# Layer 0's expert gate and up products as three rounded 32-bit products, with layer 1's q, k, v weights loaded into layer 0's buffers

## The chip, the cores and the metric

The kernel runs on one core of one Trainium2 chip. The metric is the device time of the program in microseconds: the median of three runs of each kernel. The engines are PE (TensorE, with PEld for its weight loads), DVE (VectorE), ACT (ScalarE), POOL (GpSimd) and SP (SyncE, which here only issues DMAs).

## The reference

Two layers of gated cross-attention and a mixture of experts, on x of 8 batches x 256 tokens x 256 features and a context of 256 x 192 per batch:

```python
x = x + tanh(g_xattn[0]) * L0_xattn(layernorm(x), ctx)      # 16 heads of 16
x = x + tanh(g_ffn[0])   * L0_ffn(layernorm(x))
x = x + tanh(g_xattn[1]) * L1_xattn(layernorm(x), ctx)      # scores clipped at +-10000
x = x + tanh(g_ffn[1])   * L1_ffn(layernorm(x))             # 8 experts of width 1024, top 2

# L0_ffn: 8 experts of width 128, top 4 of 8 by groups, and one shared expert, all computed densely
g = einsum('nh,ehi->eni', x, Wg)
u = einsum('nh,ehi->eni', x, Wu)
y = einsum('eni,eih->enh', silu(g) * u, Wd)
out = einsum('enh,ne->nh', y, cw) + silu(x @ Wg_s) * (x @ Wu_s) @ Wd_s
```

All is in 32-bit floats. The change concerns `g` and `u` of layer 0.

## The kernel before

One plan, written out by hand, orders everything up to the start of layer 1's FFN. `make_plan` puts named stages at numbered half-steps; a slot `g` is two half-steps, and in each slot PE makes the scores of one pair of heads twice: by query (`scores_by_query`, line 752) for the row maximum on DVE (`maxima`, line 1368), and ten slots later by key (`scores_by_key`, line 773) for the exponentials on ACT (line 1162). Eight slots make one attention unit, that is one batch of one layer; there are 16 units. Every engine walks through the same plan in order, each in its own program, and waits on semaphores for what it needs. The score product of slot `g` waits for the row maximum of slot `g-1`. ACT and DVE handle the stages of half-step `2g` behind their own work of slot `g`, and those of `2g-1` ahead of it.

Layer 0's FFN is woven into these slots with a lag: batch `b` starts at half-step `e = 2*base(0) + 2*LAG + 25 + 20*b`, so ten slots per batch. `stats` and `normal` make the normalized tokens, `turn` (line 728) transposes them on PE into a PSUM bank, ACT copies that bank to `xnT` (line 1139), and `route0` (line 836) makes the router's logits. Then come nine steps of `gate_up` (line 849), the shared expert first, and five half-steps behind each a `down0` (line 859). A step of `gate_up` fills one bank: its left half with the gate product, its right half with the up product, each summed over two halves `k` of the 256 features. ACT takes the tanh of the gate half (line 1195), DVE forms `(tanh + 1) * gate` in `act_t` (line 1508) and `hidden0 = act_t * up` (line 1512), and after `down0` DVE adds the weighted product to x (line 1526). `hidden0` has six buffers, `act_gate` and `act_t` two each.

Three PSUM banks (`banks`) are handed round in the plan's order over all stages that use one (`share_banks`): a stage may open its bank when the stage three uses earlier has released it, and `bank_release` says by which semaphore; for `turn` it is ACT's copy to `xnT`.

SP issues the loads. `load_expert` (lines 467 to 475) brings an expert's gate, up and down weights straight to their places in `w_gate0`, `w_up0` and `w_down0`; from the fourth expert on it waits for the product three experts earlier. `load_attention_weights(1)` (lines 445 to 465) loads layer 1's weights into buffers of their own (`wq[1]`, `wkv[1]`, `wo[1]`) in attention unit 6; DVE scales the q weights (`scale_queries`, line 1751) at half-step `2*base(NB) - 40`, and layer 1's first key product waits for that. Layer 1 also loads bounds for its clip into three buffers `lower` (`load_lower`, line 577). Once layer 0's FFN is over, `w_gate0` and `w_up0` hold layer 1's rows (`wide_rows`, `z_rows`). In layer 1's units DVE clips each pair's exponentials (`clip`, line 1393).

Layer 1's FFN, behind the plan, splits its weights and tokens in two parts, `hi` on ACT and `lo` on DVE, and makes each product as three rounded products hi*hi, hi*lo and lo*hi (lines 1008 and 1024; type `F32R`). The attention scores are rounded products too.

## Time and profile before

| what | value |
|---|---|
| median of 3 runs | 987.04 us (985.17 to 992.9) |
| the profiled execution, its own time | 982.38 us |
| its span, first to last instruction | 980.6 us |
| mean granted TensorE clock | 0.951 of full speed |
| PE busy | 905.1 us, 92% of the span |
| PEld busy | 746.2 us, 76% |
| DVE busy | 740.2 us, 75% |
| ACT busy | 471.6 us, 48% |
| POOL busy | 252.5 us, 26% |
| gate products, line 849 | 288 instructions, 79.6 us busy, first start 108.2, last 537.7 us |
| up products, line 849 | 288 instructions, 77.0 us busy |
| layer 1's FFN, line 1024 | 936 instructions, 264.9 us busy |

The profile is of one execution. Matmuls are pipelined: a busy time of one is from its start to its modelled end, and several overlap, so the pace of PE is read from the starts, not from the mean duration. Idle time of an engine counts only where another waits for what comes behind it. PEclk is the granted TensorE clock as a share of full speed; the trace knows two levels, 1.00 (2.4 GHz) and 0.50 (1.2 GHz), and a stretch shows their mean.

### The profile page before, as it was taken

Reading aid. Unit: us, or ns where it says so; the run is one execution under the profiler, and the core shown is the slowest. Engines: PE = TensorE matmul, PEld = TensorE weight load, DVE = VectorE, ACT = ScalarE, POOL = GpSimd, SP = SyncE. Lnnn points to the kernel's source line nnn. Section 1 sums busy time; section 2 is a strip of 40 time slices with the busy share of each in tenths; the row PEclk is TensorE's granted clock in tenths of the full one; section 3 lists DMA queues with packets and bytes.
Section 4 is the critical chain, followed back from the end, with each engine's and each line's share of the span. In section 5 each row is a group of like instructions: output and inputs, shape, how many; then the busy total and the mean of one; then the engine's idle time right before and its main releaser. Section 6 shows DMA issues by size and latency. Waiting matters only on the chain.

```text
span 980.6 us, 18579 instructions
## 1 busy us (share of the span) xinstructions
PE 905.1 (92%) x6641; PEld 746.2 (76%) x6641; DVE 740.2 (75%) x1516; ACT 471.6 (48%) x835; POOL 252.5 (26%) x385
## 2 busy tenths in 40 slices
PE   7998999999999998999988877899899999999995
PEld 6766677777767766777756554667799999999995
DVE  4555767677676767798887898978868788887783
ACT  2245544444534343344433444443356666666773
POOL 7511011020210000010101113323136566543331
PEclk9999999999999999999999977769799999999998
DMA  6977866146152346474655873342387777777772
GB/s 167 181 147 153 185 184 118 48 80 110 41 78 56 63 83 106 76 154 98 130 115 101 186 210 106 96 125 63 121 266 221 215 217 220 221 220 217 231 249 44
DMA packets 128523, 139.69 MB, mean 142 GB/s; under 512 B 12336, under 2 KB 121160, under 8 KB 128304
## 3 DMA queue, kind: packets, MB, share of 16 engines
q1 hardware_dynamic: 119296, 127.59, 52.5%
q0 software_dynamic: 7488, 10.39, 5.0%
q8 instruction: 53, 0.87, 0.4%
q10 hardware_dynamic: 1648, 0.53, 0.3%
q14 instruction: 38, 0.31, 0.1%
HBM read 108.50 MB, written 29.44 MB: 141 GB/s over the span
## 4 chain that ended last, share of the span: by engine, by line
PE 65%; DVE 18%; issue 5%; DMA 4%; ACT 3%; POOL 2%; SPq 1%; POOLq 0%; DVEq 0%; ACTq 0%
PE bank L1024 11%; PE bank L849 9%; PE by_query L1008 7%; PE by_key L1008 7%; PE bank L859 5%; DVE rowmax L1368 4%; PE value_bank L791 4%; PE by_query L752 3%; DVE probs L1393 3%; PE bank L694 3%; PE bank L738 2%; PE bank L818 2%; PE by_key L773 2%; PE bank L703 2%; DMA lower<-lower 2%
## 5 line engine op out<-in xcount | busy, mean ns | idle before, releaser
L1162 ACT ACTIVATE probs<-by_key 128x1024 f32<-128x1024 f32 x128 | 130.7, 1021 | 99.3 <-PE by_key L773 98.8
L1368 DVE TENSOR_REDUCE rowmax<-by_query 128x4 f32<-128x1024 f32 x128 | 155.6, 1215 | 27.5 <-PE by_query L752 27.5
L1903 POOL TENSOR_SCALAR rstd<-moments 128x2 f32<-128x2 f32 x32 | 10.5, 327 | 490.3 <-DVE moments L1324 490.2
L1970 POOL DMA_INDIRECT out_x<-x,token_i x39 | 68.7, 1763 | 124.3 <-ACT x L1271 94.2
L752 PE MATMUL by_query<-stack_k,stack_q 48*128 48x256 f32 x512 | 67.3, 342 | 25.3 <-DVE rowmax L1368 23.7
L1024 PE MATMUL bank<-w_hi,h_hi 128*128 128x256 f32 x312 | 88.3, 283 | 0.0
L1024 PE MATMUL bank<-w_lo,h_hi 128*128 128x256 f32 x312 | 88.3, 283 | 0.0
L1024 PE MATMUL bank<-w_hi,h_lo 128*128 128x256 f32 x312 | 88.3, 283 | 0.0
L752 PEld LDWEIGHTS by_query<-stack_k,stack_q 48*128 48x128 f32 x512 | 40.3, 194 | 63.0 <-DVE rowmax L1368 35.3
L791 PE MATMUL value_bank<-probs,values 128*32 128x256 f32 x1024 | 76.9, 423 | 10.5 <-DVE probs L1393 10.3
L859 PE MATMUL bank<-w_down,hidden 128*128 128x256 f32 x288 | 79.8, 400 | 3.8 <-DVE summed L1431 1.8
L849 PE MATMUL bank<-xnT,w_gate 128*128 128x256 f32 x288 | 79.6, 400 | 3.1 <-DVE lo L1359 2.4
L1393 DVE SCALAR_TENSOR_TENSOR probs<-probs,lower 128x1024 f32<-128x1024 f32 x64 | 78.0, 1220 | 5.9 <-DMA lower<-lower 5.9
L1195 ACT ACTIVATE act_gate<-bank 128x256 f32<-128x256 f32 x72 | 27.6, 383 | 106.4 <-PE bank L849 106.4
L849 PE MATMUL bank<-xnT,w_up 128*128 128x256 f32 x288 | 77.0, 391 | 0.0
L1526 DVE SCALAR_TENSOR_TENSOR x<-bank,expert_cols,x 128x256 f32<-128x256 f32 x144 | 62.4, 475 | 14.3 <-PE bank L859 14.3
L1957 POOL DMA_INDIRECT xs_in<-rows,token_i x39 | 61.7, 1583 | 32.0 <-DVE token_i L1788 20.4
L849 PEld LDWEIGHTS bank<-xnT,w_gate 128*128 128x128 f32 x288 | 52.9, 194 | 15.6 <-DVE lo L1359 3.4
L1792 DVE TENSOR_TENSOR w_lo<-w,w_hi 128x2048 fp32r<-128x2048 f32 x23 | 52.7, 2292 | 14.7 <-ACT w_hi L1234 14.4
L859 PEld LDWEIGHTS bank<-w_down,hidden 128*128 128x128 f32 x288 | 50.4, 192 | 17.0 <-issue 3.7
L849 PEld LDWEIGHTS bank<-xnT,w_up 128*128 128x128 f32 x288 | 56.8, 197 | 8.4
L1508 DVE SCALAR_TENSOR_TENSOR act_t<-act_gate,bank 128x256 f32<-128x256 f32 x72 | 30.1, 419 | 43.6 <-ACT act_gate L1195 42.8
(267 smaller groups left out, 2257.8 us busy)
## 6 DMA issues: line engine op xcount, KB each, us to landing
w<-in_L_ffn_W SPq DMA_DIRECT2D x46, 1024.0 KB, 7.3
lower<-lower SPq DMA_DIRECT2D x64, 256.0 KB, 5.5
stack_k<-qk SPq DMA_DIRECT2D x96, 128.0 KB, 4.9
stack_q<-qk SPq DMA_DIRECT2D x96, 128.0 KB, 6.7
qk<-hi SPq DMA_DIRECT2D x31, 256.0 KB, 2.4
qk<-lo SPq DMA_DIRECT2D x31, 256.0 KB, 2.7
rows<-w_gate SPq DMA_DIRECT2D x8, 264.0 KB, 4.7
x<-in_x SPq DMA_DIRECT2D x8, 256.0 KB, 6.4
```

Of the source, the lines that this page charges most:

```text
L752: mm = pe.matmul(by_query[:, side, t * S:t * S + S], sq[rows, p, t * P:t * P + P], sk[rows, p, :], start=True, stop=True)
L791: mm = pe.matmul(value_bank[32 * c:32 * c + 32, o:o + S], values[u % 2][:, kt, 4 * j + c, :], probs[(i + c // 2) % 4][:, kt, c % 2, :], st ...
L849: mm = pe.matmul(bank[:, half * S:half * S + S], w[:, k, e, :], turned_of(("ffn0", b))[:, k, :], start=k == 0, stop=k == 1)
L859: mm = pe.matmul(bank[:, t * D:t * D + D], hidden0[i % 6][:, t * P:t * P + P], w_down0[:, e, :], start=True, stop=True)
L1008: mm = pe.matmul(up_bank[pair][:, half * SLOTS:half * SLOTS + SLOTS], wt[:, k, j * P:j * P + P], xt[:, k, :], start=n == 0, stop=n == len( ...
L1024: mm = pe.matmul(bank[:, t * D:t * D + D], ht[:, j, t * P:t * P + P], wt[:, j, :], start=j == 0 and t == 0 and n == 0, stop=j == JH - 1 an ...
L1162: ac.activation(probs[i % 4][:, :, :, :].rearrange("p k h s -> p h k s"), by_key[:, :, :].rearrange("p h (k s) -> p h k s", k=2), ACT.Exp) ...
L1368: dv.tensor_reduce(rowmax[u % 2][:, :, p, :], by_query[:, :, :].rearrange("p h (t s) -> p h t s", t=TT), AX, ALU.max).then_inc(sem.max_don ...
L1393: dv.scalar_tensor_tensor(prob, prob, 1.0, bound, ALU.min, ALU.max).then_inc(sem.clip_done, 1)
L1526: op = dv.scalar_tensor_tensor(xt, bank[:, t * D:t * D + D], expert_cols[b % 2][:, t, e:e + 1], xt, ALU.mult, ALU.add)
L1957: po.indirect_dma_start(xs_in[i % 4][:, t, :], None, xn1_dram[:, :], bass.IndirectOffsetOnAxis(ap=token_i[:, tiles_to(i) + t:tiles_to(i) + ...
L1970: po.indirect_dma_start(out[:, :], bass.IndirectOffsetOnAxis(ap=token_i[:, n:n + 1].bitcast(U32), axis=0), ysb[i % 3][:, t, :], None, comp ...
```

## The change

The tokens of layer 0's FFN and the experts' gate and up weights are each split in `hi` (rounded) and `lo` (the rest), and a gate-and-up step becomes twelve rounded products: for each half and each `k` hi*hi, hi*lo and lo*hi. ACT rounds the turned tokens from the bank to `ffn_hi` behind its copy to `xnT`, DVE subtracts to `ffn_lo`; there is one such pair, so the copy waits for the last product of the batch before. Each expert is split once, in a new stage `split_expert`: two copies on ACT, two subtractions on DVE, ahead of the first batch's step. Raw gate and up weights land in the three `lower` buffers, and a load from the fourth expert on waits for the split three experts earlier. The first batch's products wait for the split, and every batch's for `ffn_lo`; the bank of the FFN's `turn` is released by the subtraction.

To make room, `wq` and `wkv` are one buffer each for both layers: SP loads layer 1's k, q and v weights behind the last store of layer 0's keys, the last store of its queries and the last shift rows, each after a wait for layer 0's last product with the old ones. The scaling of the q weights moves from `2*base(NB) - 40` to `- 20`, layer 1's first key product waits for loads instead, and its value products for the v weights. `hidden0` has four buffers instead of six, `act_t` is gone (DVE works in `act_gate`), and the tanh waits for the hidden product two steps back. The split experts lie where `wide_rows`, `z_rows` and the third `xnT` lie later. A few semaphores of DVE chains are merged into one.

```diff
@@ make_plan
-    at[2 * base(NB) - 40].append(("scale_queries", 1))
+    at[2 * base(NB) - 20].append(("scale_queries", 1))
+        at[e + (5 if n >= 3 else 4) + EXPERTS0_STEP * n // N0].append(("split_expert", n))
@@ bank_release
+    if stage == "turn" and n[0] == "ffn0":
+        return "ffn_lo", n[1] + 1
@@ buffers
-    wq = [sba(f"wq{l}", [P, KC, D]) for l in range(2)]
-    wkv = [sba(f"wkv{l}", [P, 2, 2 * D]) for l in range(2)]
+    wq = [sba("wq", [P, KC, D])] * 2
+    wkv = [sba("wkv", [P, 2, 2 * D])] * 2
-    hidden0 = [sba(f"hidden0_{i}", [P, S]) for i in range(6)]
+    hidden0 = [sba(f"hidden0_{i}", [P, S]) for i in range(4)]
-    act_t = [sba(f"act_t{i}", [P, S]) for i in range(2)]
+    w_gate_hi, w_gate_lo, w_up_hi, w_up_lo = (sbe(name, [P, KC, N0, I0]) for name in
+                                              ("w_gate_hi", "w_gate_lo", "w_up_hi", "w_up_lo"))
+    ffn_hi, ffn_lo = sbe("ffn_hi", [P, KC, S]), sbe("ffn_lo", [P, KC, S])
@@ sync: load_expert, store_keys, store_queries, place_shift, load_lower
             if n >= 3:
-                sp.wait_ge(sem.gu_done, n - 2)
+                sp.wait_ge(sem.w0_lo, n - 2)
...
+            if u == NB - 1:
+                load_keys_weights(1)
...
+            if u == NB - 1:
+                load_query_weights(1)
...
+            if u == NB - 1:
+                load_value_weights()
@@ tensor: kprod, vprod, gate_up
+                pe.wait_ge(sem.key_w_in, 48)
+                pe.wait_ge(sem.attn_w_in, ATTN_W[1] - 16)
...
             if b == 0:
-                pe.wait_ge(expert_in[n % 3], 48 * (n // 3 + 1))
-            pe.wait_ge(sem.xnT_ready, no + 1)
-            for half, w in enumerate((w_gate0, w_up0)):
+                pe.wait_ge(sem.w0_lo, n + 1)
+            pe.wait_ge(sem.ffn_lo, b + 1)
+            for half, (w_hi, w_lo) in enumerate(((w_gate_hi, w_gate_lo), (w_up_hi, w_up_lo))):
                 for k in range(KC):
-                    mm = pe.matmul(bank[:, half * S:half * S + S], w[:, k, e, :], turned_of(("ffn0", b))[:, k, :],
-                                   start=k == 0, stop=k == 1)
+                    hi, lo = w_hi[:, k, e, :], w_lo[:, k, e, :]
+                    for part, (w, xt) in enumerate(((hi, ffn_hi), (hi, ffn_lo), (lo, ffn_hi))):
+                        mm = pe.matmul(bank[:, half * S:half * S + S], w, xt[:, k, :],
+                                       start=k == 0 and part == 0, stop=k == 1 and part == 2)
@@ scalar: turn, split_expert, gate_up
+            if kind == "ffn0":
+                if n:
+                    ac.wait_ge(sem.gu_done, N0 * n)
+                ac.activation(ffn_hi[:, :, :], banks[BANK_OF["turn", norm][0]][:, :].rearrange("p (k s) -> p k s", k=KC),
+                              ACT.Copy).then_inc(sem.ffn_hi, 1)
+
+        def split_expert(n):
+            e = n - 1 if n else E0
+            ac.wait_ge(expert_in[n % 3], 48 * (n // 3 + 1))
+            ac.activation(w_gate_hi[:, :, e, :], raw_gate(n), ACT.Copy)
+            ac.activation(w_up_hi[:, :, e, :], raw_up(n), ACT.Copy).then_inc(sem.w0_hi, 1)
...
-                ac.wait_ge(sem.half_done, i - 1)
+                ac.wait_ge(sem.h_ready, i - 1)
@@ vector: turn, split_expert
+        def turn(norm):
+            kind, n = norm
+            if kind != "ffn0":
+                return
+            dv.wait_ge(sem.ffn_hi, n + 1)
+            dv.tensor_tensor(ffn_lo[:, :, :], banks[BANK_OF["turn", norm][0]][:, :].rearrange("p (k s) -> p k s", k=KC),
+                             ffn_hi[:, :, :].bitcast(F32), ALU.subtract).then_inc(sem.ffn_lo, 1)
+
+        def split_expert(n):
+            e = n - 1 if n else E0
+            dv.wait_ge(sem.w0_hi, n + 1)
+            for hi, lo, raw in ((w_gate_hi, w_gate_lo, raw_gate(n)), (w_up_hi, w_up_lo, raw_up(n))):
+                op = dv.tensor_tensor(lo[:, :, e, :], raw, hi[:, :, e, :].bitcast(F32), ALU.subtract)
+            op.then_inc(sem.w0_lo, 1)
```

## Rows read from the trace of the kernel before

**Rows 1.** Windows: stretch, length, busy PE PEld DVE ACT POOL, PEclk, DMA share, GB/s.

```profile
107.00:152.00 45.00, 43.85 (x300) 33.05 (x300) 31.62 (x80) 20.81 (x42) 5.47 (x17) 1.00 0.68 157
152.00:202.00 50.00, 48.81 (x335) 37.41 (x335) 37.22 (x92) 22.50 (x41) 5.46 (x17) 1.00 0.53 98
202.00:257.00 55.00, 54.31 (x357) 41.76 (x355) 38.90 (x98) 24.04 (x42) 8.76 (x26) 0.97 0.41 73
257.00:313.00 56.00, 53.10 (x349) 39.95 (x350) 38.39 (x98) 23.08 (x46) 5.46 (x17) 0.97 0.32 60
313.00:365.00 52.00, 50.08 (x343) 36.93 (x341) 36.61 (x91) 21.98 (x43) 4.24 (x16) 1.00 0.39 73
365.00:423.00 58.00, 53.94 (x343) 40.08 (x341) 47.15 (x102) 23.49 (x46) 4.80 (x16) 0.94 0.59 105
423.00:480.00 57.00, 53.00 (x358) 40.50 (x359) 49.68 (x108) 24.73 (x46) 6.80 (x24) 1.00 0.63 129
480.00:540.00 60.00, 52.69 (x352) 39.72 (x351) 48.73 (x105) 23.51 (x47) 3.20 (x8) 0.97 0.50 104
```

**Rows 2.** Waits of PE, 107 to 540 us: us in total, times, longest.

```profile
PE by_query L752 <- DVE rowmax L1368: 8.3, 7, 2.9
```

**Rows 3.** Timeline of PE: start, us, line, operation; a gate-and-up step, then scores.

```profile
264.61 1.03 PE L849 MATMUL bank<-xnT,w_gate 128*128 128x256 f32 x4
265.48 1.03 PE L849 MATMUL bank<-xnT,w_up 128*128 128x256 f32 x4
266.34 0.60 PE L801 MATMUL bank<-ident,weighted 128*128 128x128 f32 x4
266.87 0.51 PE L752 MATMUL by_query<-stack_k,stack_q 48*128 48x256 f32 x4
267.21 0.40 PE L773 MATMUL by_key<-stack_q,stack_k 64*128 64x256 f32 x4
```

**Rows 4.** Windows, PE alone, layer 1's FFN: length, busy (xstarts), PEclk, DMA, GB/s.

```profile
720.00:740.00 20.00, 20.00 (x170) 1.00 0.75 262
```

**Rows 5.** Groups by form; the last from DVE between 107 and 540 us.

```profile
L1247 ACT ACTIVATE xs_hi<-value_bank 128x512 fp32r<-128x512 f32 x8 | 4.8, 598 | 5.7 <-PE value_bank L992 5.7
L1805 DVE TENSOR_TENSOR xs_lo<-value_bank,xs_hi 128x512 fp32r<-128x512 f32 x8 | 5.5, 691 | 8.3 <-ACT xs_hi L1247 8.3
L1825 DVE TENSOR_TENSOR h_lo<-x,h_hi 128x256 fp32r<-128x256 f32 x28 | 12.0, 428 | 1.0
...
L1508 DVE SCALAR_TENSOR_TENSOR act_t<-act_gate,bank 128x256 f32<-128x256 f32 x72 | 30.1, 419 | 43.6 <-ACT act_gate L1195 42.8 <-issue 0.2
```

**Rows 6.** Timeline of all engines in the slot at 257 us.

```profile
259.38 0.60 ACT L1139 ACTIVATE xnT<-bank 128x512 f32<-128x512 f32 x1 [0.47 <-PE bank L728]
260.14 0.87 DVE L1526 SCALAR_TENSOR_TENSOR x<-bank,expert_cols,x 128x256 f32<-128x256 f32 x2
262.02 1.89 PE L738 MATMUL bank<-xnT,wq 128*128 128x256 f32 x8
```

**Rows 7.** First batch: timelines of SyncE's queue and ACT; DMA issues, us to landing.

```profile
118.25 0.47 SPq L475 DMA_DIRECT2D w_down<-in_L_ffn_Wd  x1
...
120.73 1.02 ACT L1162 ACTIVATE probs<-by_key 128x1024 f32<-128x1024 f32 x1 [2.05 <-PE by_key L773]
...
w_down<-in_L_ffn_Wd SPq DMA_DIRECT2D x8, 128.0 KB, 4.8
```

**Rows 8.** Windows: PE alone at 392 us, then all engines, columns as before.

```profile
392.00:396.00 4.00, 4.00 (x16) 0.50 0.62 94
...
380.00:540.00 160.00, 144.84 (x934) 109.05 (x935) 133.41 (x283) 65.13 (x124) 13.65 (x46) 0.97 0.53 107
540.00:660.00 120.00, 100.59 (x721) 68.33 (x719) 103.28 (x231) 54.77 (x89) 28.71 (x62) 0.74 0.56 143
```

**Rows 9.** Timelines of SyncE's queue and PE before the v weights' first use.

```profile
308.19 2.40 SPq L566 DMA_DIRECT2D stack_q<-shiftT  x4
...
321.10 1.03 PE L872 MATMUL bank<-wkv,ctx_sum 96*8 96x256 f32 x4
```

More of the change, by code:

```diff
@@ L315, in build @@
     xn = [sba(f"xn{i}", [P, TT, D]) for i in range(2)]
-    xnT = [sba(f"xnT{i}", [P, KC, S]) for i in range(3)]
+    xnT = [sba(f"xnT{i}", [P, KC, S]) for i in range(2)]
     ctxT = [sba(f"ctxT{i}", [P, 2, S]) for i in range(3)]
@@ L1130, in turn @@
                 ac.wait_ge(sem.q_mm, n)
-            elif kind == "ffn0" and n >= 2:
-                ac.wait_ge(sem.gu_done, N0 * (n - 1))
+            elif kind == "ffn0" and n:
+                ac.wait_ge(sem.routed0, n)
             elif kind == "finish" and n >= 3:
@@ L1344, in kprod @@
             else:
-                for t in wkv + ctxT:
+                for t in wkv[:1] + ctxT:
                     dv.memset(t[CROWS:P, :, :], 0.0)
```

127 lines of the change are left out of this document (70 added, 57 removed).

## The prediction

> **What bounds the kernel now.** I began with the page: busy shares, then the 40 slices, to find where the edited lines run. The gate and up products (line 849) run from 108 to 539 us. I then cut that part into eight stretches with the view of windows, one for each batch of layer 0's FFN: each runs from the slot of the batch's first gate product to the slot in which the next batch's tokens are turned. The reader is to see two regimes [rows 1]. In the first five stretches TensorE (PE) is busy 95 to 99% of the time and VectorE (DVE) 69 to 74%: PE is the bound, and whatever shortens PE there shortens the kernel. In the last three, layer 1's attention has begun on the same slots with its clip on DVE; DVE stands at 81 to 87% and PE at 88 to 93%, so the two take turns as the bound. The view of waits says the same from PE's side: in 433 us it is busy 410, and the largest entry among its waits is the score product that waits for DVE's row maximum [rows 2]. DVE in turn idles mostly behind PE: of its waits in this part the longest are for the tanh that follows a gate product [rows 5]. So DVE also gains when that product gets shorter.
>
> **What is removed.** One gate-and-up step is four 32-bit products, which the trace shows as eight instructions. In the timeline the gate half starts at 264.61, the up half at 265.48, the next operation at 266.34 [rows 3]: 1.73 us for eight, 0.216 us apart. The sum over 72 steps is 124.6 us of PE.
>
> **What is added on PE.** Twelve rounded products take their place (three for each of two halves and two k). The kernel has products of just this kind and shape (128 by 128 weights, 256 columns, new weights each time) in layer 1's FFN: 170 start in 20 us [rows 4], so 0.1176 us apart, and twelve take 1.41 us. A step saves 0.32 us, 72 steps 23.0 us. That row is of a long dense run. Against it stand the scores, which are rounded products too and run in groups of four in the same slots: the group at 266.87 is followed by the next at 267.21, 0.085 us apart [rows 3]; they use fewer rows of the array (48 of 128), so they bound the price from below (12 x 0.085 = 1.02 us, saving 0.71). From above, the nearest row is the 0.216 us of the present instruction: twelve at that pace would be 2.59 us, a loss of 0.86. The dense row has the very form of the new instruction, so I take 0.1176; the saving is gone only at 0.144.
>
> A rule for this: the Trainium skill, page "FP8 and Floating Point Precision", section "TensorE Precision Notes", says that true FP32 makes four passes through the array. By it three rounded products would be 3/4 of the time, 1.30 us, and 72 steps would save 31 us; the trace differs a little (0.1176, where a quarter of 0.432 is 0.108), and the sum goes by the rows.
>
> **What is added on ScalarE (ACT) and DVE.** Each batch gets one more copy of 128x512 out of PSUM on ACT (0.60 us) and one subtraction of that shape on DVE (0.69 us) [rows 5]. Once, in the first batch, each of the nine experts gets two ACT copies and two DVE subtractions of 128x256. The DVE one is 0.43 us [rows 5], so 9 x 2 x 0.43 = 7.7 us. The ACT copy is half of the 0.60 us copy in size, so 18 x 0.60 = 10.8 us bounds it from above and half of that from below. ACT is busy 39 to 46% of every stretch [rows 1], which covers either; without that cover it would cost between 5 and 11 us.
>
> **The batch handover.** The split tokens have one buffer, so a batch's copy waits for the last gate product of the batch before. That product stands before the turn in PE's order, so the wait itself is over when the turn is. What is longer is the way from turn to first product: copy 0.6, second copy 0.6, subtraction 0.69, about 1.9 us against 0.6. Queued behind it are, on ACT, the exponentials of the next slot and the value copy; on DVE the routing steps and the next slot's row maximum, for which the next but one score product waits. The turn's bank is also held until the subtraction. In the slot at 257 us the copy starts at 259.38, and the product that needs the third bank after the turn's, so the turn's bank again, starts at 262.02 [rows 6]: the two copies last until 260.6, DVE is busy until 261.0 with the update that starts at 260.14, and the subtraction ends at 261.7. It fits with 0.3 us to spare. The cover is gone where DVE is full, in two of the last three batches; there I charge 0.7 us each.
>
> **Smaller edits.** Raw experts go through the three buffers that layer 1's bounds use later, so a load waits for a split instead of for a product, which is earlier. But the split stands a slot ahead of the product it feeds: the last of expert 4's three loads is issued at 118.25 and such loads land after 4.8 us [rows 7], at 123.1; ACT reaches that split behind the exponentials that start at 120.73 and take 1.02 [rows 7], at 121.8, so ACT stands 1.3 us, and behind it the tanh that DVE and then PE's down product wait for. I charge 1.3 us once; the others have more room. Layer 1's q, k and v weights are now loaded by SyncE only after layer 0's last use, each behind a store or a shift. The tightest is the v weight: its issue comes behind the shift rows issued from 308.19 to 310.6, it lands about 5 us later if it behaves as the expert loads do [rows 7], and its first reader starts at 321.10 [rows 9]. It is hidden by 5 us; if late, PE would stand for the difference. The k and q weights have several slots. The number of issues is the same. Four hidden buffers instead of six, two fewer scratch tiles and chained waits through one semaphore cost nothing: the down product that frees a buffer stands about four plan places ahead on PE, which is the cover; without it DVE would wait for one down product, four instructions at 0.216, or 0.9 us. The moved scaling of the q weights is one DVE operation on 128x512, at most 0.7 us by the row of that size, in another slot.
>
> **The sum.** First batch: DVE's 31.6 us grow by 7.7 and 0.7 to 40.0, and the stretch, shortened by PE's 2.9, would be 42.1 [rows 1]: 95% full, in order. I take no gain, and the late load: +1.3 us (bounds -2.9 and +5). Next four batches, PE-bound: 36 x 0.32 = 11.5 us; PE is idle 1 to 5% already, mostly behind DVE, so I take 0.9 of it: -10.4 (bounds -7 and -11.5). Last three: 27 x 0.32 = 8.6; with DVE the bound about half the time I take half, less the two handovers of 0.7: -2.9 (bounds +1 and -7). After 540 us nothing changes but the start. Together -12.0 us. The profiled execution took 982.38 us (span 980.6, 1.8 outside it), so 970.4 on its own scale. The median of the runs shown is 987.04, 4.7 us more; on that scale the forecast is 975.0.
>
> **The rivals.**
> *All of the gain arrives.* PE alone sets all eight stretches, the DVE additions fall into its idle time: -23, 964.0 us. For it: DVE's idle time is mostly behind the product that shrinks [rows 5]. Against it: the full first batch and the 81 to 87% of the last three [rows 1]. Chance 0.15.
> *DVE takes it.* DVE gets 7.7 + 8 x 0.69 = 13.2 us more; if all of that lies on the path and PE's saving counts for about half (11.5), the time is 988.7, within 1%; anything from 980 to 992 belongs here. For it: DVE is in order, and each row maximum stands behind whatever is queued there. Against it: a quarter of DVE's time is free in the PE-bound stretches. Chance 0.25.
> *The clock falls (slower).* TensorE's clock shows two levels, and after PE has stood idle it goes to the lower one, 1.2 instead of 2.4 GHz: from 392 to 396 us it was granted 0.50 and 16 instructions started [rows 8]. From 380 to 540 it was granted 0.97 in the mean; from 540 to 660, the same attention without these products and PE less busy, 0.74 [rows 8]. A shorter product leaves PE with more idle time in the DVE-bound stretches, so it may drop more often there. From 380 to 540 PE is busy 144.8 us; at 0.82 in place of 0.97 that becomes 171, 26 more, and with the 12 gained the time is 1001. It decides from about 0.84, where it costs the 22 us that make the kernel 1% slower. Against it: four of the eight stretches show 1.00 in the mean, and the lowest is 0.94 [rows 1]. Chance 0.15. The Trainium skill, page "TensorE: Matmul & The Clock Gate", section "What's actually happening", says that the throttled state is the default and activity releases it; by that rule less work on PE can cost clock, and the trace agrees with its 0.97 and 0.74.
> *The edit does not do what it says* would be a spacing of 0.144 us or more in these short groups; no saving, 987 to 992, counted with the second rival.
>
> **How the numbers follow.** The forecast, a gain of 7 to 17 us, has 0.45; its own range is 970 to 980. About 1% is what a measurement of this kernel can tell from no change: 9.9 us. Of the forecast's 0.45 some 0.32 lie beyond that; with the first rival 0.47 are faster. The rest of the forecast and the second rival make 0.38 the same; the third, 0.15, is slower. The range goes from 962 (all of the gain, and 2 us of scatter) to 991 (the second rival), and leaves out the slower case and a little below.
>
> **What would show it.** Right: line 849's successor with twelve instructions per step 0.118 us apart; the four middle stretches each some 2.5 us shorter, the first no shorter, the last three about 1 us each; DVE above 85% in the first. Wrong: PE idle time behind the row maximum grown by more than 10 us; ACT waiting for expert loads by several microseconds at once; a granted clock below 0.9 between 380 and 540; a PE wait for the v weights near 321.

## The result and the profile after

The changed kernel took 979.49 us (median of 12 executions, 974.4 to 985.3) and the kernel before, beside it, 986.76 (12 executions, 981.4 to 993.1). The ratio is 0.9945, 95% interval 0.9918 to 0.9972. By this ratio it is faster by 0.55%, or 5.4 us, a little under half of the 12 us that were forecast; the two medians lie 7.3 us apart. Both are less than the 1% named as the least that one measurement tells from no change. Over all sessions of this study the kernel before has 104 executions with a mean of 986.5 ± 0.3 us and the changed one 34 with 979.1 ± 0.6. So the change is worth 7.4 ± 0.7 us (here and below ± is one standard error). The means of the kernel before lie between 985.1 and 987.9 us from session to session, so a difference of 2 us between runs of two sessions says little.

The page of the changed kernel: the span, the busy rows, and the granted clock in 40 slices.

```profile
span 978.5 us, 19165 instructions
...
PE 888.3 (91%) x6929; PEld 753.1 (77%) x6929; DVE 748.8 (77%) x1541; ACT 479.8 (49%) x861; POOL 252.6 (26%) x385
...
PEclk9999999999999999999999985779799999999998
```

PE is busy 16.8 us less than before, DVE 8.6 and ACT 8.2 us more. The span of this one profile is only 2.1 us shorter than that of before, 980.6; why it understates the change is told below (run before2).

The windows of the changed kernel answer to [rows 1]: the eight batch stretches with the same columns, then the two long stretches of [rows 8], then two short ones inside the first stretch.

```profile
107.06:155.42 48.36, 42.13 (x328) 33.80 (x327) 37.10 (x97) 23.41 (x50) 5.58 (x17) 0.96 0.61 133
155.42:205.75 50.33, 48.23 (x383) 38.95 (x382) 38.36 (x93) 24.41 (x48) 5.51 (x17) 1.00 0.54 98
205.75:256.34 50.59, 49.41 (x390) 40.30 (x389) 39.04 (x99) 24.38 (x43) 8.80 (x26) 1.00 0.46 86
256.34:310.14 53.80, 50.23 (x383) 39.83 (x382) 38.74 (x99) 23.50 (x46) 5.49 (x17) 0.97 0.32 59
310.14:359.92 49.78, 47.35 (x378) 37.14 (x377) 37.21 (x92) 21.98 (x43) 4.26 (x16) 1.00 0.41 86
359.92:415.06 55.14, 50.08 (x380) 39.94 (x379) 46.86 (x102) 24.46 (x47) 4.82 (x16) 0.97 0.57 108
415.06:470.70 55.64, 50.31 (x390) 40.28 (x389) 50.61 (x110) 25.11 (x46) 6.83 (x24) 1.00 0.63 133
470.70:529.73 59.03, 50.75 (x380) 41.18 (x379) 47.87 (x103) 23.41 (x46) 3.20 (x8) 0.94 0.53 106
...
380.00:529.73 149.73, 133.40 (x1003) 107.21 (x1001) 128.11 (x272) 62.55 (x119) 12.71 (x40) 0.97 0.56 113
529.73:660.00 130.27, 110.38 (x786) 77.18 (x786) 109.79 (x246) 58.51 (x95) 31.60 (x63) 0.76 0.60 142
...
125.26:129.44 4.18, 0.75 (x10) 0.54 (x9) 1.57 (x5) 2.35 (x7) 1.43 (x3) 1.00 1.12 342
129.44:137.44 8.00, 8.00 (x37) 6.83 (x37) 3.46 (x6) 2.54 (x6) 0.00 (x0) 0.79 0.64 166
```

The first stretch has become longer and the later ones shorter, except the last: it takes 59.03 us at a clock of 0.94, beside 59.17 and 57.55 us in two profiles of before (table below). The clock from 380 us to the end of the stretches is 0.97 in the mean, as before, and behind them 0.76 beside 0.74. The stretch from 125.26 to 129.44 is where the first batch loses: PE is busy 0.75 us of 4.18, while the DMA engines move 342 GB/s. The Trainium skill, page "DMA: Bandwidth & Descriptors", section "Specifications", gives about 358 GB/s as the HBM limit of one core, and this row stands close below it. Whether that limit sets the landing of the loads, no run here shows.

The waits of the changed kernel from 107 to 540 us (us in total, times, longest), the first to be read beside [rows 2]:

```profile
PE by_query L788 <- DVE rowmax L1418: 14.2, 15, 3.2
...
PE bank L887 <- DVE hidden L1575: 4.1, 2, 3.4
...
ACT w_gate_hi L1189 <- DMA w_down<-in_L_ffn_Wd: 5.5, 1, 5.5
```

PE now waits for the row maximum 15 times instead of 7 (to 529.73 us, where the last stretch ends, it is 12.7 us in 13 waits). ACT waits once, for 5.5 us, for the load of one expert, and behind it stands the longest of PE's new waits.

The timeline of the changed kernel around that wait (start, us, engine, operation; in brackets the idle time ahead and what ended it), sorted by engine:

```profile
111.65 3.53 SPq L572 DMA_DIRECT2D stack_k<-qk  x6
115.28 2.75 SPq L585 DMA_DIRECT2D stack_q<-qk  x6
...
119.05 0.47 SPq L498 DMA_DIRECT2D w_down<-in_L_ffn_Wd  x1
...
120.57 1.02 ACT L1212 ACTIVATE probs<-by_key 128x1024 f32<-128x1024 f32 x1 [2.34 <-PE by_key L809]
127.08 0.42 ACT L1189 ACTIVATE w_gate_hi<-lower 128x256 fp32r<-128x256 f32 x1 [5.49 <-DMA w_down<-in_L_ffn_Wd]
127.71 0.36 ACT L1245 ACTIVATE act_gate<-bank 128x256 f32<-128x256 f32 x1
127.84 0.43 DVE L1565 TENSOR_TENSOR w_gate_lo<-lower,w_gate_hi 128x256 fp32r<-128x256 f32 x1 [3.25 <-ACT w_up_hi L1190]
128.97 0.42 DVE L1575 TENSOR_TENSOR hidden<-act_gate,bank 128x256 f32<-128x256 f32 x1
129.44 0.38 PE L887 MATMUL bank<-ffn_hi,w_gate_hi 128*128 128x256 f32 x1 [3.43 <-DVE hidden L1575]
```

The load of the fifth expert (number 4) is issued at 119.05 behind twelve issues of the score stacks, and its split starts when it has landed, at 127.08, 8.0 us after the issue. Behind the split on ACT stands the tanh of the step before (127.71), behind that on DVE the hidden product (128.97), and PE's next gate product waits 3.43 us for it. Then PE runs the next 8.0 us at a granted clock of 0.79. The slot, counted from its score product to that of the next, takes 12.18 us (125.26 to 137.44); in the kernel before it takes 7.35.

The same load in the kernel before, the issue at 118.25 of [rows 7], by itself (the view of its line, 118.2 to 118.6 us):

```profile
DMA to landing us min/median/max: 6.9/6.9/6.9
```

It landed after 6.9 us there, not after the 4.8 that is the median of its kind, and no engine was held up by it.

The timeline of PE through one step at a later place, in the kernel before and then in the changed kernel: the down product ahead of the step, and the scores behind it.

```profile
238.98 1.03 PE L859 MATMUL bank<-w_down,hidden 128*128 128x256 f32 x4
...
241.66 0.50 PE L752 MATMUL by_query<-stack_k,stack_q 48*128 48x256 f32 x4
```

```profile
238.96 1.03 PE L897 MATMUL bank<-w_down,hidden 128*128 128x256 f32 x4
239.63 0.47 PE L887 MATMUL bank<-ffn_hi,w_gate_hi 128*128 128x256 f32 x1
239.94 0.28 PE L887 MATMUL bank<-ffn_lo,w_gate_hi 128*128 128x256 f32 x1
240.06 0.29 PE L887 MATMUL bank<-ffn_hi,w_gate_lo 128*128 128x256 f32 x1
...
241.13 0.28 PE L887 MATMUL bank<-ffn_hi,w_up_lo 128*128 128x256 f32 x1
241.34 0.50 PE L788 MATMUL by_query<-stack_k,stack_q 48*128 48x256 f32 x4
```

From the down product to the scores it was 2.68 us and is 2.38: a step that runs without waits saves 0.30 us. Within a group the products start 0.12 us apart; only the first stands 0.3 us ahead of the second.

### The profile page after: what moved, and what is told of

It reads as the page before. It is cut to its first block, busy times and chain, and to the rows that moved or that the text cites. A ratio compares the mean times of both kernels' runs of the same rounds, so it can differ in the third digit from the quotient of the medians.

```text
span 978.5 us, 19165 instructions
## 1 busy us (share of the span) xinstructions
PE 888.3 (91%) x6929; PEld 753.1 (77%) x6929; DVE 748.8 (77%) x1541; ACT 479.8 (49%) x861; POOL 252.6 (26%) x385
## 4 chain that ended last, share of the span: by engine, by line
PE 56%; DVE 20%; issue 6%; DMA 6%; ACT 4%; POOL 3%; SPq 3%; POOLq 0%; DVEq 0%; ACTq 0%
PE bank L1063 11%; PE by_query L1047 7%; PE by_key L1047 7%; PE bank L887 5%; DVE rowmax L1418 4%; PE bank L897 4%; DVE probs L1443 3%; PE value_bank L827 3%; PE by_query L788 3%; PE bank L728 2%; PE bank L774 2%; PE bank L854 2%; DVE x L1589 2%; PE bank L739 2%; PE by_key L809 2%
## 5 line engine op out<-in xcount | busy, mean ns | idle before, releaser
L1965 POOL TENSOR_SCALAR rstd<-moments 128x2 f32<-128x2 f32 x32 | 10.5, 328 | 482.0 <-DVE moments L1374 481.9
L827 PE MATMUL value_bank<-probs,values 128*32 128x256 f32 x1024 | 74.8, 413 | 10.7 <-DVE probs L1443 10.6
L1063 PEld LDWEIGHTS bank<-w_hi,h_hi 128*128 128x128 f32 x312 | 59.9, 192 | 0.0
L1063 PEld LDWEIGHTS bank<-w_lo,h_hi 128*128 128x128 f32 x312 | 59.9, 192 | 0.0
L1063 PEld LDWEIGHTS bank<-w_hi,h_lo 128*128 128x128 f32 x312 | 59.9, 192 | 0.0
L1887 DVE TENSOR_TENSOR h_lo<-x,h_hi 128x512 fp32r<-128x512 f32 (+1 forms) x92 | 56.4, 613 | 3.2
L887 PE MATMUL bank<-ffn_hi,w_gate_hi 128*128 128x256 f32 x144 | 51.9, 361 | 7.4 <-DVE hidden L1575 4.1
```

Of the source, the lines that this page charges most:

```text
L827: mm = pe.matmul(value_bank[32 * c:32 * c + 32, o:o + S], values[u % 2][:, kt, 4 * j + c, :], probs[(i + c // 2) % 4][:, kt, c % 2, :], st ...
L887: mm = pe.matmul(bank[:, half * S:half * S + S], w, xt[:, k, :], start=k == 0 and part == 0, stop=k == 1 and part == 2)
L1063: mm = pe.matmul(bank[:, t * D:t * D + D], ht[:, j, t * P:t * P + P], wt[:, j, :], start=j == 0 and t == 0 and n == 0, stop=j == JH - 1 an ...
```

## The experiments

Lengths of the batch stretches, each from a score product to the score product that opens the next stretch (us; again and again2 are two more profiles of the changed kernel, before2 one more of the kernel before):

| profile | 1 | 2 | 3 | 4 | 5 | 6 | 7 | 8 | sum |
|---|---|---|---|---|---|---|---|---|---|
| before | 43.97 | 51.70 | 54.32 | 55.77 | 51.96 | 58.18 | 56.76 | 59.17 | 431.8 |
| before2 | 43.95 | 51.71 | 52.64 | 54.17 | 51.95 | 56.56 | 58.44 | 57.55 | 427.0 |
| after | 48.36 | 50.33 | 50.59 | 53.80 | 49.78 | 55.14 | 55.64 | 59.03 | 422.7 |
| again | 44.09 | 50.31 | 50.60 | 52.26 | 51.27 | 53.68 | 57.19 | 59.02 | 418.4 |
| again2 | 49.77 | 50.29 | 50.56 | 52.26 | 49.77 | 53.67 | 55.63 | 59.06 | 421.0 |
| early2 | 43.42 | 50.29 | 50.56 | 53.67 | 49.78 | 53.68 | 55.61 | 59.05 | 416.1 |

From the second column on, entries that differ by 1.5 to 1.7 us between profiles of one kernel are mostly single slots that ran at the lower clock in one execution and not in the other. So means over the profiles, or the least of each column, are compared below. The letters A and B are given anew in each expectation.

### again: the changed kernel once more

No edit.

> The changed kernel once more, for a second profile. Its first profile shows a standstill of all engines at the start of layer 1's FFN: PE's first product at 709.45 us, ACT's first relu 3.6 us later (1.8 us in the kernel before), and about 5 us lost by 722 us. Theory A (that standstill belongs to one execution): the relu stands under 2.2 us behind the first product here, and the time stays at 0.994 of before. Theory B (the changed program brings it every time): 3 us or more again, and the whole gain of the first 700 us, 7 us, arrives as 3 to 5 us. In both the slot in which expert 4 is split (slot 48, from 125.3 us) takes about 12 us again where it took 7.35 before.

976.99 us (12 executions, mean 978.0 ± 0.9), ratio 0.9911 (0.9879 to 0.9943). The standstill at the start of layer 1's FFN came again: two copies (xs_hi, on ACT) that start 5.3 us apart in the first profile of before were about 10 apart here too, so B. The wait for expert 4's load was shorter. ACT's timeline in this run:

```profile
125.20 0.42 ACT L1189 ACTIVATE w_gate_hi<-lower 128x256 fp32r<-128x256 f32 x1 [2.83 <-DMA w_down<-in_L_ffn_Wd]
```

The load took 6.2 us to land (issued at 119.02), ACT stood 2.83 us, and the slot took 7.90 us instead of 12.18. One kernel, two executions, 4.3 us apart at one place.

### early and early2: the loads two half-steps earlier

```diff
-        at[e + 1 + EXPERTS0_STEP * n // N0 if n >= 3 else e - 1 + n].append(("load_expert", n))
+        at[e - 1 + EXPERTS0_STEP * n // N0 if n >= 3 else e - 1 + n].append(("load_expert", n))
```

The loads of the experts from the fourth on stand ahead of the stacks in SyncE's queue; nothing else changes.

> The changed kernel with the loads of experts 3 to 8 two half-steps earlier in the plan, so that expert 4's stands ahead of the twelve stack loads on SP's queue. Theory A (expert 4's load is issued too late, and ACT, DVE and PE stand one behind the other on its split): the slot of the split takes 7 to 8 us and not 12.2, the first batch ends about 5 us sooner, and the time falls to 0.988 to 0.991 of before. Rival B (the transfers, not the issue, are late, as the DMA engines are full from 118 to 129 us, share above 1.1): the slot stays above 10 us and the time at 0.994. Rival C (the first batch is mended but what follows gives it back): the slot is short, and the time stays above 0.993.

> The changed kernel with the loads of experts 3 to 8 two half-steps earlier, once more, since its first interval (0.984 to 0.993) still holds the changed kernel's own ratio. Theory A (the late load costs the changed kernel 0.6 to 6.3 us in an execution, as its three profiles show, and the earlier issue ends it): the slot of expert 4's split takes 7.2 us again, and the time is 0.985 to 0.990 of before. Rival B (the first profile was a lucky one): the slot takes 8 us or more, and the time is 0.991 to 0.995.

976.2 us (6 executions), ratio 0.9885 (0.9841 to 0.9929), and in the second session 977.23 (8 executions), 0.9902 (0.9868 to 0.9936). The timelines of SyncE's queue and ACT in early2:

```profile
113.47 0.47 SPq L498 DMA_DIRECT2D w_down<-in_L_ffn_Wd  x1
114.04 2.74 SPq L572 DMA_DIRECT2D stack_k<-qk  x6
116.88 2.74 SPq L585 DMA_DIRECT2D stack_q<-qk  x6
...
122.80 1.02 ACT L1212 ACTIVATE probs<-by_key 128x1024 f32<-128x1024 f32 x1 [2.34 <-PE by_key L809]
123.72 0.41 ACT L1189 ACTIVATE w_gate_hi<-lower 128x256 fp32r<-128x256 f32 x1
```

ACT goes from the exponentials straight into the split, with no wait, and the slot takes 7.23 us in the one profile and 7.22 in the other: A both times, though the second ratio lies just above A's 0.990. The load is issued 4 to 6 us earlier and also lands sooner, 3.0 and 3.2 us after its issue. Over both sessions the mean is 976.0 ± 0.7 us, 3.1 ± 0.9 below the changed kernel and 10.5 below the kernel before. The whole first stretch is 43.42 us, shorter than before by 0.5.

### late: the same loads two half-steps later

```diff
-        at[e + 1 + EXPERTS0_STEP * n // N0 if n >= 3 else e - 1 + n].append(("load_expert", n))
+        at[e + 3 + EXPERTS0_STEP * n // N0 if n >= 3 else e - 1 + n].append(("load_expert", n))
```

> The changed kernel with the loads of experts 3 to 8 two half-steps later. Theory A (the split stands on the load, and all engines behind the split): the slot of expert 4's split takes 13 us or more, later ones of the first batch grow too, and the time rises by 5 to 15 us over the changed kernel, to 0.997 to 1.007 of before. Rival B (the loads have room, and the slot's length is chance): 0.990 to 0.995 as before this edit.

981.33 us (10 executions), ratio 0.9966 (0.9939 to 0.9993), mean 3.1 ± 1.2 above the changed kernel (2.7 ± 1.5 above again2, its run in the same session). Now it is expert 3's load that comes behind the stacks. ACT's timeline in that slot, which takes 13.39 us:

```profile
128.82 0.42 ACT L1189 ACTIVATE w_gate_hi<-lower 128x256 fp32r<-128x256 f32 x1 [7.09 <-DMA w_down<-in_L_ffn_Wd]
```

The wait moved with the load, one slot ahead, and the first stretch grew to 52.08 us. The slot's length is that of A, one slot ahead of where A had it; the time moved by less than A's 5 us. The pair settles place and cause in the traces: the queue position alone moves the wait. The time falls with the earlier loads by more than three standard errors; that it rises with the later ones is seen at about two.

### threesplit: experts 3 to 8 neither loaded nor split

```diff
-    for n in range(N0):
+    for n in range(3):
...
+            e = n % 3 - 1 if n % 3 else E0
```

> The changed kernel where experts 3 to 8 use the weights of experts 0 to 2 again (another result): no load and no split of an expert behind the third, all products as they were. Theory A (the late load is the first batch's loss, the additions on ACT and DVE are hidden): about the time of the kernel with early loads, 0.988 to 0.991 of before. Rival B (the copies and subtractions of the splits themselves, 0.8 us on ACT and 0.8 us on DVE for each expert, set slots of the first batch): 4 us or more below the kernel with early loads.

973.99 us (6 executions, mean 973.1 ± 1.2), ratio 0.9856 (0.9811 to 0.9902). The slot took 7.06 us, beside 7.23 in early; the first stretch 42.24 beside 43.42. By the stretches six experts' splits with their loads cost 1.2 us once the wait is gone, by the timed means 2.9 ± 1.4: between A and B, nearer to A. Half of the 1.2 us lies in the slot before (4.87 beside 5.53), where DVE's hidden product comes 0.7 us later behind the subtractions of a split.

### fullprod: four 32-bit products again, all splits kept

```diff
-                    hi, lo = w_hi[:, k, e, :], w_lo[:, k, e, :]
-                    for part, (w, xt) in enumerate(((hi, ffn_hi), (hi, ffn_lo), (lo, ffn_hi))):
-                        mm = pe.matmul(bank[:, half * S:half * S + S], w, xt[:, k, :],
-                                       start=k == 0 and part == 0, stop=k == 1 and part == 2)
+                    mm = pe.matmul(bank[:, half * S:half * S + S], w[:, k, e, :].bitcast(F32), turned_of(("ffn0", b))[:, k, :],
+                                   start=k == 0, stop=k == 1)
```

> The changed kernel with the gate and up products as four full 32-bit products of the unsplit tokens again (with rounded weights, so a slightly different result); all splits, loads and waits stay. Theory A (the three rounded products save 0.3 us in nine slots of ten behind the first batch, and the additions cost only the 5 us of the first batch): 1.003 to 1.008 of before, 9 to 13 us above the changed kernel. Rival B (the products' saving is mostly hidden behind DVE and ACT, and the additions cost little): 0.997 to 1.001.

988.98 us (12 executions, mean 989.4 ± 1.5), ratio 1.0017 (0.9979 to 1.0055). The timed difference is 10.3 ± 1.6 us (989.4 less 979.1), inside A's 9 to 13; the ratio lies between A and B. The eight stretches sum to 431.8 us against 420.7 in the mean of the changed kernel's three profiles, 11.1 more: 4.8 in the first, 5.7 in the next four and 0.6 in the last three. But ACT waited 6.91 us for expert 4 here and the slot took 14.82, 3.6 more than in that mean, and that is the landing of a load and not the products. Without it 7.5 us are left; whether the other executions of fullprod had so long a wait is not known.

### before2: the kernel before once more

No edit.

> The kernel before once more, for a second profile. All profiles of changed kernels so far lose 4.6 us at the start of layer 1's FFN: ACT's second copy to xs_hi stands 9.9 to 10.0 us behind the first, and 5.27 us in the one profile of before. Theory A (the loss came with the change): 5.3 us here again. Rival B (it comes and goes with the execution or the chip): about 10 us here. By either the time is that of before.

985.45 us (10 executions), ratio to the other runs of the same kernel 0.9975 (0.9951 to 0.9999). Two sessions of one kernel differ by a quarter of a per cent, and the interval only just leaves that out: so far do these intervals wander. The place in question is the start of layer 1's FFN. ACT's timeline there in the first profile of before and in before2:

```profile
715.47 0.60 ACT L1247 ACTIVATE xs_hi<-value_bank 128x512 fp32r<-128x512 f32 x1 [5.70 <-PE value_bank L992]
...
720.74 0.60 ACT L1247 ACTIVATE xs_hi<-bank 128x512 fp32r<-128x512 f32 x1
```

```profile
714.18 0.60 ACT L1247 ACTIVATE xs_hi<-value_bank 128x512 fp32r<-128x512 f32 x1 [6.19 <-PE value_bank L992]
...
723.39 0.60 ACT L1247 ACTIVATE xs_hi<-bank 128x512 fp32r<-128x512 f32 x1
```

The two xs_hi copies start 5.3 and 9.2 us apart, and 9.9 in the changed kernel (708.07 and 718.00). The 4 to 5 us more are there in before2 as in the changed kernel, and in 13 of the 14 profiles of this study; only the one profile from which the prediction was made lacks them. So the change does not cause them: B. They are the larger part of why the two spans of the section above differ by only 2.1 us: behind the stretches the changed kernel's profile is 7.0 us longer than that of before. They are also of the size of the 4.7 us by which the profiled execution of before lay under its median.

### plain: the changed kernel without products and splits

```diff
-        at[e + (5 if n >= 3 else 4) + EXPERTS0_STEP * n // N0].append(("split_expert", n))
...
-                    for part, (w, xt) in enumerate(((hi, ffn_hi), (hi, ffn_lo), (lo, ffn_hi))):
-                        mm = pe.matmul(bank[:, half * S:half * S + S], w, xt[:, k, :],
-                                       start=k == 0 and part == 0, stop=k == 1 and part == 2)
+                    mm = pe.matmul(bank[:, half * S:half * S + S], w[:, k, e, :], turned_of(("ffn0", b))[:, k, :],
+                                   start=k == 0, stop=k == 1)
```

The weights are loaded straight into their place; the shared q, k and v buffers, the smaller pools and the moved scaling stay.

> The changed kernel without its products and splits: gate and up products as four 32-bit products of whole tokens and weights, loaded straight into their tiles as before; what stays of the change is layer 1's q, k, v weights in the place of layer 0's, the separate row tiles, and the smaller sets of buffers. Theory A (the prediction: this part costs nothing, and the loss at the start of layer 1's FFN hangs on the splits): 0.998 to 1.002 of before, the two xs_hi copies 5.3 us apart. Rival B (the loss at layer 1's FFN hangs on this part): 1.003 to 1.006 of before, the copies 10 us apart.

984.49 us (12 executions from 973 to 990, mean 983.1 ± 1.3), ratio 0.9946 (0.9914 to 0.9977); the two copies are 9.83 us apart. Neither theory has both: the copies are B's, the ratio is below A's. The mean lies 3.4 ± 1.4 us under that of before. The stretches (43.89, 51.70, 52.08, 54.02, 51.86, 54.53, 56.74, 58.94, against the least of the two profiles of before: 43.95, 51.70, 52.64, 54.17, 51.95, 56.56, 56.76, 57.55) show where: the third is 0.6 us shorter and the sixth 2.0; the last is longer by one slot at the lower clock.

In the third it is one slot, 4.91 us instead of 5.38 and 5.39: just ahead of it the kernel before scales layer 1's q weights on DVE (at 201.55, 0.42 us), and this operation has moved. In the sixth it is two neighbouring slots. Their window in before2 and in plain:

```profile
378.17:394.89 16.72, 14.38 (x77) 10.12 (x78) 12.49 (x32) 5.58 (x9) 0.38 (x2) 0.90 0.27 50
```

```profile
377.33:392.14 14.81, 12.82 (x76) 9.09 (x76) 12.56 (x32) 5.59 (x9) 0.39 (x2) 1.00 0.21 51
```

PE's wait for DVE's hidden product there is 0.92 us in before2 and 0.57 in plain, and the clock falls in before2 (and in the first profile of before, where the two slots take 18.32 us) but not in plain. fullprod, the other kernel with 32-bit products, has the same 4.91 and 14.81. So 2.4 us, or 4.0 against the first profile of before, come from the rest of the edit and not from the products; which part of it shortens the two slots was not tried. By the timed means the 7.4 us are then about 3.4 ± 1.4 gained by the rest of the edit, 6.3 ± 2.0 lost by the splits and their loads (fullprod less plain), and 10.3 ± 1.6 gained by the products.

### again2: the changed kernel a third time

No edit.

> The changed kernel a third time, for a third look at the slot in which expert 4 is split. It took 7.35 us in the kernel before, and 12.18 and 7.90 us in the two profiles of the changed kernel. Theory A (the landing of expert 4's load decides, and it lands in some executions 4 to 5 us later than in others): 7.8 to 13 us here, and ACT's idle time ahead of the split follows the load's landing. Rival B (12.18 us was a single accident): 7.8 to 8.0 us. The time is 0.990 to 0.995 of before by either.

979.06 us (10 executions), ratio 0.9937 (0.9909 to 0.9966). The timeline of ACT, and the windows of the waiting part of the slot and of the rest of it:

```profile
128.62 0.42 ACT L1189 ACTIVATE w_gate_hi<-lower 128x256 fp32r<-128x256 f32 x1 [5.75 <-DMA w_down<-in_L_ffn_Wd]
```

```profile
126.52:130.97 4.45, 0.74 (x9) 0.53 (x8) 1.56 (x5) 2.35 (x6) 1.42 (x3) 0.90 0.98 304
130.97:140.15 9.18, 9.18 (x38) 7.89 (x38) 3.46 (x6) 2.54 (x6) 0.00 (x0) 0.68 0.54 141
```

The load landed 8.35 us after its issue, the slot took 13.63 us, and PE ran 9.18 us of it at a clock of 0.68 after its idle time: A.

### behind: early loads, and the split behind the gate product of its half-step

```diff
+    e = 2 * base(0) + 2 * LAG + 25
+    for n in range(N0):
+        at[e + (5 if n >= 3 else 4) + EXPERTS0_STEP * n // N0].append(("split_expert", n))
```

The same line is taken out where it stood ahead of the steps, and the loads are those of early.

> The changed kernel with the loads of experts 3 to 8 two half-steps earlier, and each split behind the tanh and the hidden products of its half-step instead of ahead of them. Theory A (the first batch loses by late loads and by splits that stand ahead of the hidden products on DVE): the two slots from 119.7 us take 4.9 and 7.1 us as in the kernel with three splits (5.5 and 7.9 or more in the changed kernel), and the time is 0.984 to 0.988 of before, 4 to 8 us below the changed kernel. Rival B (the order is of no matter; PE then waits for the split instead): 5.5 us or more in one of the two, and 0.989 to 0.992.

976.66 us (6 executions, mean 976.0 ± 1.3), ratio 0.989 (0.9856 to 0.9924). No gain over early: the two slots took 5.55 and 7.20 us, as in early, and two later slots of the first stretch grew by 1.2 and 1.3 us, so that it took 45.51. So B; the 0.7 us that a split costs can't be had by this order.

### eight: two products a part instead of three

```diff
-                    for part, (w, xt) in enumerate(((hi, ffn_hi), (hi, ffn_lo), (lo, ffn_hi))):
+                    for part, (w, xt) in enumerate(((hi, ffn_hi), (lo, ffn_hi))):
```

> The changed kernel without the hi*lo product of lo tokens, so eight products for a gate-and-up step and not twelve (a less exact result): a step's products take 0.94 us and not 1.41. Theory A (PE sets some 44 of the 80 slots, as their shrinking by 0.30 us shows): those slots shrink by another 0.47 us or somewhat less, 12 to 20 us in all, to 0.972 to 0.980 of before. Rival B (DVE is next behind PE, as the prediction's rival had it): less than 6 us in all, 0.986 or more, and PE waits for rowmax in most slots.

969.16 us (4 executions, mean 969.4 ± 0.9), ratio 0.9823 (0.9786 to 0.9859): 9.7 ± 1.1 us below the changed kernel, between A and B. Four products fewer a step are 4 x 0.118 = 0.47 us, 34 us in 72 steps; under a third of it arrives. The slots in which PE is the bound do shrink by 0.47; in the others PE waits for DVE. Windows of eight and of again2 over the same stretch, and the waits there:

```profile
160.00:480.00 320.00, 288.04 (x2153) 223.13 (x2154) 259.74 (x615) 148.01 (x280) 35.53 (x116) 0.97 0.50 97
```

```profile
PE by_query L788 <- DVE rowmax L1418: 13.9, 12, 2.6
```

```profile
160.00:480.00 320.00, 300.42 (x2360) 240.90 (x2358) 258.47 (x612) 148.16 (x280) 35.63 (x116) 1.00 0.47 97
```

```profile
PE by_query L788 <- DVE rowmax L1418: 7.2, 8, 2.0
```

PE is busy 12.4 us less, DVE as much as before, and the wait for the row maximum doubles; the granted clock goes from 1.00 to 0.97. The Trainium skill, page "TensorE: Matmul & The Clock Gate", section "What's actually happening", has it that activity is what releases the throttle; this pair of rows agrees, by a small amount and from one profile each.

### nolowtokens: no low part of the tokens

```diff
-                    for part, (w, xt) in enumerate(((hi, ffn_hi), (hi, ffn_lo), (lo, ffn_hi))):
+                    for part, (w, xt) in enumerate(((hi, ffn_hi), (hi, ffn_hi), (lo, ffn_hi))):
```

The subtraction that makes `ffn_lo` is gone from DVE, with its wait.

> The changed kernel without the lo part of the tokens: DVE's subtraction to ffn_lo (0.68 us a batch) and the wait for it are gone, and the hi tokens stand in its place in the middle products (a less exact result, the same twelve products). In batches 2 to 5 some 28 slots shrank by 0.30 us, and five slots behind a token split grew by 0.2 to 0.3 us. Theory A (the token split is what takes part of the gain back): those slots shrink again, by 1.3 us in batches 2 to 5 and some 2.5 us in all; 0.988 to 0.990 of before. Rival B (the slots that grew stand behind DVE's rowmax or the exponentials, whose chain the shorter products do not shorten): less than 0.5 us, and 0.991 to 0.994.

974.87 us (4 executions), ratio 0.9881 (0.983 to 0.9931). By the slots it is B: none of the five grown slots became shorter, so the subtraction at the batch handover is hidden. The time lies lower, as A has it, but so does the first stretch: its load landed early (5.3 us after its issue), ACT stood 2.31 us and the slot took 7.38.

### The wait for the late expert, over all runs

| run | ACT waits at that split, us | that slot, us |
|---|---|---|
| before | no such wait | 7.35 |
| early, early2, behind | 0 | 7.23, 7.22, 7.20 |
| nolowtokens | 2.31 | 7.38 |
| again | 2.83 | 7.90 |
| after | 5.49 | 12.18 |
| again2 | 5.75 | 13.63 |
| eight | 6.37 | 12.93 |
| fullprod | 6.91 | 14.82 |
| late (expert 3) | 7.09 | 13.39 |

A wait of up to 2.8 us costs half a microsecond. One of 5.5 us and more costs 5 to 8 (the slot of late is another, 5.5 us long in early): PE stands behind it, and the products that follow run at the lower clock for part of the slot. No run lies in between.

## Why the prediction was right or wrong

The terms of its sum, beside the stretches (means of the profiles: three of the changed kernel, two of before):

| part | forecast | means | least of each column |
|---|---|---|---|
| first batch | +1.3 | 47.41 - 43.96 = +3.4 | 44.09 - 43.95 = +0.1 |
| next four | -10.4 | 203.94 - 212.11 = -8.2 | 202.88 - 210.46 = -7.6 |
| last three | -2.9 | 169.35 - 173.33 = -4.0 | 168.32 - 170.87 = -2.6 |
| together | -12.0 | -8.7 | -10.0 |

The timed difference is -7.4 ± 0.7. Two terms failed in size: the load of the first batch, and the share of the saving that arrives in the next four; the last three came out in size but not for their reason.

**The price of a step: right.** 0.30 us saved, 0.32 forecast; the dense run of [rows 4] was the right row for groups of twelve too. The products alone brought 7.5 us by the stretches and 10.3 by the timed means (fullprod), of 23.0 for 72 steps.

**The first batch: the term that failed, in size.** The mechanism was the forecast one, the load of expert 4 behind the stacks and ACT waiting at its split. Its size was wrong in two places. First, the landing was taken as the median of [rows 7], 4.8 us, where the load at this place, behind twelve stack issues, landed after 8.0, 6.2 and 8.3 us in the three profiles of the changed kernel. The trace of before could have told it: that very load took 6.9 us there, and with it the wait would have been 3.4 us. Second, the wait was charged as ACT's alone: 1.3 us for 1.3. The prediction named the tanh and the down product behind it but did not follow them on: PE stands, and after that runs at the lower clock, so that 5.5 us of ACT's waiting became 4.8 us of the slot (12.18 - 7.35); a wait of 2.3 to 2.8 us, on the other hand, cost at most 0.6. That ACT waits several microseconds at once was among the signs of error that it named. Moving the loads took this out and gave back 3.1 ± 0.9 us. The upper bound of +5 held the mean of the term, +3.4, but not again2's +5.8. That DVE would fill the stretch to 95% was wrong too: it is busy 37.10 of 48.36 us, 77%, because the stretch is longer, and 37.10 is less than the 40.0 of the sum. With the wait gone (early2) the first stretch does gain a little, 0.5 us, where nothing was forecast.

**The next four batches: mis-sized.** Forecast 36 steps at 0.32, of which 0.9 arrive. In fact 26 of the 36 steps shrink by 0.30 and two by 0.2, together 8.2 us, and the rest not at all; where PE arrives earlier it waits for DVE, and three slots grow by 0.15 to 0.4. That leaves the 7.6 us of the table, a share of 0.66 of 11.5; 0.8 of it is in plain too, so the products' own share is 0.59. The idle 1 to 5% of [rows 1] is an average, and it hid that in some slots PE and DVE were already level. The wait for the row maximum grew by 4.4 us over the same slots (8.3 in [rows 2], 12.7), less than the 10 named as a sign of error, and eight, with products shortened further, shows the same slots giving nothing.

**The last three: right by luck,** -2.6 to -4.0 against -2.9. The two slots of the sixth stretch that are shown under plain make up 2.2 us of it (16.72 us in before2, 14.50 in again and again2), and plain and fullprod, whose products are the old ones, gain 1.9 there as well: it is the rest of the edit, which the prediction put at nothing. Against the least of these two kernels in each column (54.53, 56.74 and 57.29) the shorter products gain 0.2 us in the three batches together. Fourteen of the 27 steps do shrink by 0.3 us, but other slots grow, as PE waits for DVE or runs at the lower clock.

**The rivals.** That the clock falls did not come in the mean: 0.97 from 380 us to the last product, as before. It did come in the last stretch: 0.94 in all nine profiles with twelve products a step, and 0.97, 1.00, 0.97 and 1.00 in the four with 32-bit ones (before, before2, plain, fullprod). Two slots there grow with it, by 0.7 to 1.5 us each against before2. The row of before2, beside the one of the changed kernel that starts at 470.70:

```profile
477.04:534.59 57.55, 50.24 (x344) 38.37 (x344) 47.70 (x103) 22.93 (x45) 3.20 (x8) 1.00 0.46 108
```

That all of the gain arrives fell with the first batch and the slots held by DVE. That DVE takes it is right for eight of the 36 middle steps and for most of the last three batches; its time, 988.7, was too high, since the splits and the subtractions are hidden but for about 1 us by the stretches (threesplit, nolowtokens). The measured 979.5 us lies between the forecast's 975.0 and this rival's 988.7, at the edge of both their ranges.

**Edits costed at nothing.** They show no cost: no wait of PE for the v weights, and no stretch of plain longer than in before but for slots at the lower clock. But they are not nothing: plain shows a gain of 2.4 us at least, 0.5 of it where the scaling of the q weights stood. The forecast has no term for it, and without it the changed kernel would have fallen further short.

**The base.** The sum was set on the median by adding 4.7 us, the distance of the profiled execution, and that was right in size: that execution lacked the 4 to 5 us at the start of layer 1's FFN. Had the result been read from two spans alone, it would have been 2.1 us.

## What to carry to other kernels

When an edit gives an in-order engine a new reader of a load, price the load by its own landing in the trace, at its place in the queue, and not by the median of its kind, and follow the wait through the engines behind it to PE and its clock; then move the issue forward, which here was one index and 3 us. A share such as "0.9 of the saving arrives" should be counted from slots, by asking in which of them the other engine is already level. Run the change without its main part too: what was put at nothing may be part of the gain. Profile both kernels more than once before reading a difference of a few microseconds off two spans.

## What the runs showed of the hardware

- A load's landing time is not a property of the load: the same expert load landed 5.3 to 8.9 us after its issue in the nine profiles in which it stands behind the twelve stack issues, and after 3.0, 3.2 and 5.1 us in the three (early, early2, behind) in which it stands ahead of them.
- A PE idle time of 3.43 us cost 4.8 us in all (12.18 - 7.35): the 8.0 us behind it ran at a granted clock of 0.79. In again2 9.18 us ran at 0.68, and the slot lost 6.3.
- One place can take two lengths without any edit: the slot that starts at 386.40 us in the changed kernel's first profile took 5.79 us there, at a clock of 0.71, and 4.34 at 1.00 in again.
- At the start of layer 1's FFN ACT's second copy stands 9.0 to 10.1 us behind the first in 13 of 14 profiles, of both kernels, and 5.3 in one. Between the copies the DMA share was 0.86 in that one, 1.00 in before2 and 0.95 in the changed kernel. Its cause is not settled, and no experiment was made on it.
- One kernel, measured in three sessions, gave 0.9945, 0.9911 and 0.9937, and the kernel before against itself 0.9975: differences of a third of a per cent between two sessions should not be read from one interval.
